# Criss-cross attention, fp32, on eight cores: own q and k projected from high and low fp32r parts, two lines of a group transposed on TensorE, four slots for the row sums

**Profiler page.** The page is one execution under the profiler, slowest core; times in us unless marked ns, Lnnn a source line. Parts: engine busy times, 40 slices in busy tenths (PEclk is TensorE's granted clock), DMA queues, the critical chain, the costliest instruction groups (busy, mean ns, idle before and its releaser), DMA issues.

```text
span 549.4 us, 9902 instructions; the slowest of 8 cores (544.4 to 549.4 us)
## 1 busy us (share of the span) xinstructions
PE 495.3 (90%) x2882; PEld 361.3 (66%) x2882; DVE 307.0 (56%) x629; ACT 190.4 (35%) x549; POOL 168.7 (31%) x140
## 2 busy tenths in 40 slices
PE   3997888889889887875899999999999999999996
PEld 2763555545546555532588888888888888888885
DVE  0534344444444443356666676777767666686763
ACT  0532323333323333323244433444234442344410
POOL 1000000000000000005266557555575556665470
PEclk9997999999989999977599999999999999999999
DMA  7999999999999999996627555775567655676312
GB/s 213 321 343 312 317 329 314 319 318 323 314 318 329 320 309 325 267 323 198 194 88 199 159 170 166 229 190 158 172 172 231 179 160 175 177 231 169 139 76 78
DMA packets 26697, 128.05 MB, mean 233 GB/s; under 512 B 3198, under 2 KB 3198, under 8 KB 16542
## 3 DMA queue, kind: packets, MB, share of 16 engines
q1 hardware_dynamic: 26646, 127.42, 75.5%
HBM read 93.78 MB, written 33.55 MB: 232 GB/s over the span
## 4 chain that ended last, share of the span: by engine, by line
PE 62%; DMA 29%; DVE 4%; issue 2%; SPq 1%; ACT 1%; DVEq 0%; ACTq 0%
DMA row_sums<-ost 28%; PE ps_y L844 11%; PE ps_y L846 11%; PE ps_y L845 11%; PE ps_t L834 5%; PE ps_y L732 4%; PE ps_e L758 3%; PE ps_z L792 3%; PE ps_z L819 3%; PE ps_z L817 3%; PE ps_z L818 3%; DVE ost L610 2%; PE ps_p L778 2%; PE ps_y L739 2%; DMA tiles<-x_rows 1%
## 5 line engine op out<-in xcount | busy, mean ns | idle before, releaser
L377 POOL TENSOR_TENSOR x_lo<-tiles,x_hi 128x512 fp32r<-128x512 f32 x64 | 82.6, 1292 | 117.4 <-ACT x_hi L462 117.4
L610 DVE COPY ost<-ps_z 128x512 f32<-128x512 f32 x64 | 41.5, 686 | 121.1 <-DMA row_sums<-ost 120.1
L844 PE MATMUL ps_y<-wv_hi,t_hi 128*128 128x512 f32 x256 | 105.9, 414 | 0.7 <-DVE t_lo L615 0.7
L792 PE MATMUL ps_z<-x_lines_in,pt_row 128*64 128x512 f32 x192 | 71.0, 689 | 34.4 <-DVE ost L610 34.3
L846 PE MATMUL ps_y<-wv_hi,t_lo 128*128 128x512 f32 x256 | 100.5, 393 | 0.0
L845 PE MATMUL ps_y<-wv_lo,t_hi 128*128 128x512 f32 x256 | 99.8, 390 | 0.0
L469 ACT ACTIVATE t_hi<-ps_t 128x512 fp32r<-128x512 f32 x64 | 38.1, 595 | 154.1 <-PE ps_t L834 154.0
L383 POOL TENSOR_TENSOR xb<-tiles,gbv 128x512 f32<-128x512 f32 x64 | 82.4, 1290 | 1.2 <-DVE ost L642 1.2
L389 POOL TENSOR_TENSOR wv_lo<-xb,wv_hi 128x512 fp32r<-128x512 f32 x4 | 5.2, 1312 | 245.2 <-ACT wv_hi L479 245.2
L732 PEld LDWEIGHTS ps_y<-tiles,wqk 128*128 128x128 f32 x256 | 48.2, 199 | 41.6 <-issue 36.1
L732 PE MATMUL ps_y<-tiles,wqk 128*128 128x256 f32 x256 | 67.0, 407 | 8.9 <-DMA tiles<-x_rows 8.9
(11 more groups left out here) (58 smaller groups left out, 634.1 us busy)
## 6 DMA issues: line engine op xcount, KB each, us to landing
tiles<-x_rows SPq DMA_DIRECT2D x31, 1024.0 KB, 15.7
x_lines_in<-x_lines SPq DMA_DIRECT2D x32, 768.0 KB, 17.6
row_sums<-ost SPq DMA_DIRECT2D x64, 256.0 KB, 11.3
tiles<-x_cols SPq DMA_DIRECT2D x16, 1024.0 KB, 9.4
tiles<-row_sums SPq DMA_DIRECT2D x15, 1024.0 KB, 8.4
out<-ost SPq DMA_DIRECT2D x15, 1024.0 KB, 6.3
tiles<-x_rows SPq DMA_DIRECT2D x4, 256.0 KB, 7.6
xb<-w_v SPq DMA_DIRECT2D x1, 1024.0 KB, 13.6
```

The source lines that it names most:

```text
L377: nc.gpsimd.tensor_tensor(x_lo[:, r, :], x_col(c, r), f32(x_hi[:, r, :]), ALU.subtract).then_inc(xcl_ok, 1)
L610: nc.vector.tensor_copy(ost[:, g.s, pair * C:(pair + 1) * C], ps_z[pair][:, :]).then_inc(zw_ok, 1)
L792: nc.tensor.matmul(ps_z[pair][second * WH:(second + 1) * WH, :], pt_row[:, g.s, r * WH:(r + 1) * WH], x_row(g, r), start=True, stop=True). ...
L844: nc.tensor.matmul(bank, t_hi[:, r, l], wv_hi[:, ck, :], start=ck == 0, stop=False)
```

**Old kernel.**

- time, median of 3 (us): 546.9 (546.47 to 547.66)
- the profiled execution's own time (us): 550.97
- its span, slowest core (us): 549.4 (cores 544.4 to 549.4)
- mean granted clock of TensorE, by core: 0.958 to 0.972
- busy, share of the span: TensorE, VectorE, ScalarE, GpSimd: 90%, 56%, 35%, 31%
- moved, and mean rate over the span: 128.05 MB, 233 GB/s
- chain that ended last: TensorE 62%, DMA 29% (28% is `row_sums<-ost`), VectorE 4%

**Reference program.**

```python
# x: (4, 512, 128, 128) fp32; Wq, Wk: (64, 512); Wv: (512, 512)
q = einsum('oc,bchw->bohw', Wq, x) + bq;  k = ... Wk, bk;  v = ... Wv, bv
energy_H = einsum('bchw,bciw->bhwi', q, k)      # along the column, diagonal masked to -inf
energy_W = einsum('bchw,bchj->bhwj', q, k)      # along the row
attn = softmax(concatenate([energy_H, energy_W], -1), -1)
attn_H, attn_W = attn[..., :128], attn[..., 128:]
out = einsum('bciw,bhwi->bchw', v, attn_H) + einsum('bchj,bhwj->bchw', v, attn_W)
return gamma[0] * out + x
```

**Patch.** The own half of a tile is rounded to fp32r on ScalarE and the remainder formed on GpSimd; three fp32r matmuls a block stand for one fp32 matmul. The weights are split once, at the start. Lines loaded from memory go from three to two, and two are transposed on TensorE, one kept by ScalarE and one by VectorE. The row sums take turns in four slots made of the same `ost`. The ring of transposed lines has three places of two lines for four places of one.

```diff
-LOADED = 3
+LOADED = 2
+TURNED = LINES - LOADED
-T_RING = 4
+T_RING = 3
+O_RING = 4
...
+            def own_high(g, ck=None):                      # ScalarE
+                if g.n == 0:
+                    act.wait_ge(x_first[ck], 16)
+                else:
+                    act.wait_ge(x_in[g.n % X_RING], ...)
+                wait(act, own_mm, g.n - 1)
+                nc.scalar.activation(own_part(x_hi, g, ck), own_tile(g, ck), ACT.Copy).then_inc(own_hi_ok, 1)
...
+            def own_low(g, ck=None):                       # GpSimd
+                pool.wait_ge(own_hi_ok, ck + 1 if g.n == 0 else g.n + CK)
+                nc.gpsimd.tensor_tensor(own_part(x_lo, g, ck), own_tile(g, ck), f32(own_part(x_hi, g, ck)),
+                                        ALU.subtract).then_inc(own_lo_ok, 1)
...
             def project_own(g):                            # TensorE
...
-                    nc.tensor.matmul(ps_y[g.s][:, 0:OWN]..., wqk[:, ck, :],
-                                     x_block(g, ck)[:, :, 0:WH], start=ck == 0, stop=ck == CK - 1)
+                    pe.wait_ge(own_lo_ok, ck + 1 if g.n == 0 else g.n + CK)
+                    nc.tensor.matmul(bank, wqk_hi[:, ck, :], own_part(x_hi, g, ck), start=ck == 0, stop=False)
+                    nc.tensor.matmul(bank, wqk_lo[:, ck, :], own_part(x_hi, g, ck), start=False, stop=False)
+                    last = nc.tensor.matmul(bank, wqk_hi[:, ck, :], own_part(x_lo, g, ck), start=False,
+                                            stop=ck == CK - 1)
+                last.then_inc(own_mm, 1)
...
+            nc.scalar.activation(wqk_hi[:, :, :], wqk[:, :, :], ACT.Copy).then_inc(wsplit, 1)
+            for ck in range(CK):
+                own_high(row(0), ck)
+            own_high(row(1))
             for g in range(-3, NR):                        # ScalarE's order
                 keep_lower(g + 2); exps(g + 1); pt_high(g + 1)
-                if third:
-                    keep_third(third)
+                for r in range(LOADED, LINES):
+                    if turn and turn.turned(r) % 2 == 0:
+                        keep_turned(turn, r)
+                if row(g + 5):
+                    own_high(row(g + 5))
...
             for g in range(-3, NR):                        # VectorE's order
...
                 if keep:
                     keep_own(keep)
+                for r in range(LOADED, LINES):
+                    if turn and turn.turned(r) % 2 == 1:
+                        keep_turned(turn, r)
...
             def keep_sums(g, pair):                        # VectorE
-                    wait(dve, stored[g.s], g.n // 2 * 32)
+                    wait(dve, sums_stored[g.n % O_RING], g.n // O_RING * 32)
...
                 if project:                                # TensorE's order
                     project_other(project)
-                    transpose_x(project, LOADED)
+                    for r in range(LOADED, LINES):
+                        transpose_x(project, r)
```

More of the change, by code:

```diff
@@ L90, in loads, with turned @@
         return self.n // ring + 1
+    def turned(self, r):
+        return self.n * TURNED + r - LOADED
     def all_line(self, r):
@@ L119, in criss_cross @@
         x_lines_in = sb("x_lines_in", [P, L_RING, LOADED * C])
-        x_third = sb("x_third", [P, T_RING, C])
+        x_turned = sb("x_turned", [P, T_RING, TURNED * C])
         x_hi = sb("x_hi", [P, LINES, C], F32R)
@@ L137, in criss_cross @@
         wqk = sb("wqk", [P, CK, P])
+        wqk_hi = sb("wqk_hi", [P, CK, P], F32R)
+        wqk_lo = sb("wqk_lo", [P, CK, P], F32R)
         wv_hi = sb("wv_hi", [P, CK, C], F32R)
@@ L176, in criss_cross @@
         last_in = sem("last_in")
+        sums_stored = [sem(f"sums_stored{i}") for i in range(O_RING)]
         stored = [sem(f"stored{i}") for i in range(2)]
@@ L183, in criss_cross @@
         wv_split = sem("wv_split")
+        wsplit = sem("wsplit")
+        own_hi_ok = sem("own_hi_ok")
+        own_lo_ok = sem("own_lo_ok")
+        own_mm = sem("own_mm")
         qk_mm = sem("qk_mm")
@@ L198, in criss_cross @@
         xt_mm = sem("xt_mm")
-        third_ok = sem("third_ok")
+        turned_ok = [sem(f"turned_ok{i}") for i in range(2)]
         z_mm = sem("z_mm")
@@ L219, in x_tile, with own_part, own_tile @@
             return tiles[:, g.n % X_RING, :]
+        def own_part(buffer, g, ck=None):
+            v = buffer[:, :, :].rearrange("p r n -> p (r n)")[:, g.s * CK * OWN:(g.s + 1) * CK * OWN]
+            v = v.rearrange("p (m n) -> p m n", n=WH)
+            return v if ck is None else v[:, ck * LINES:(ck + 1) * LINES]
+        def own_tile(g, ck=None):
+            v = x_tile(g).rearrange("p (m n) -> p m n", n=P)[:, :, 0:WH]
+            return v if ck is None else v[:, ck * LINES:(ck + 1) * LINES]
         def x_row(g, r):
-            if r == LOADED:
-                return x_third[:, g.n % T_RING, :]
+            if r >= LOADED:
+                return x_turned[:, g.n % T_RING, (r - LOADED) * C:(r - LOADED + 1) * C]
             return x_lines_in[:, g.n % L_RING, r * C:(r + 1) * C]
@@ L230, in x_col, with sums_out @@
             return tiles[:, x_col_slot(c), r * C:(r + 1) * C]
+        def sums_out(g, pair):
+            first = (g.n % O_RING * PAIRS + pair) * C
+            return ost[:, :, :].rearrange("p s n -> p (s n)")[:, first:first + C]
         def sums_slot(c):
@@ L243, in tile_done @@
             def tile_done(g):
-                sp.wait_ge(xt_mm, g.n + 1)
+                sp.wait_ge(xt_mm, (g.n + 1) * TURNED)
             def load_x(g):
@@ L276, in load_early_sums @@
                 tile_done(last_in_slot(sums_slot(c)))
-                for slot in range(2):
-                    sp.wait_ge(stored[slot], (NR - LATE) // 2 * 32)
+                for slot in range(O_RING):
+                    sp.wait_ge(sums_stored[slot], (NR - LATE - slot + O_RING - 1) // O_RING * 32)
                 for second in range(2):
@@ L286, in store_sums @@
                 sp.wait_ge(zw_ok, (g.n + 1) * PAIRS)
+                sums = ost[:, :, :].rearrange("p s (o a c) -> p (s o) a c", o=O_RING // 2, c=C)
                 for second in range(2):
@@ L290, in store_sums @@
                                  .rearrange("a (w c) -> w a c", c=C),
-                                 ost[second * WH:(second + 1) * WH, g.s, 0:PAIRS * C]
-                                 .rearrange("w (a c) -> w a c", c=C)).then_inc(stored[g.s], 16)
+                                 sums[second * WH:(second + 1) * WH, g.n % O_RING]
+                                 ).then_inc(sums_stored[g.n % O_RING], 16)
             def store_output(c, first, past, landed):
@@ L305, in late_sums @@
                         sp.dma_start(tiles[line:line + 1, sums_slot(c0), :],
-                                     ost[second * WH:second * WH + LINES, g.s,
-                                         pair * C:(pair + 1) * C]).then_inc(last_in, 16)
+                                     sums_out(g, pair)[second * WH:second * WH + LINES]).then_inc(last_in, 16)
             c0 = group(NR)
@@ L342, in _ @@
             tile_done(last_in_slot(sums_slot(group(NR + 1))))
-            for s in range(2):
-                sp.wait_ge(stored[s], NR // 2 * 32)
+            for slot in range(O_RING):
+                sp.wait_ge(sums_stored[slot], NR // O_RING * 32)
             load_sums(group(NR + 1))
@@ L358, in _ @@
             for s in range(2):
-                sp.wait_ge(stored[s], NR // 2 * 32 + NC // 2 * 16)
+                sp.wait_ge(stored[s], NC // 2 * 16)
             sp.wait_ge(tail_stored, 16)
@@ L390, in wv_low @@
                                         ALU.subtract).then_inc(wv_split, 1)
+            for ck in range(CK):
+                own_low(row(0), ck)
+            for g in range(1, NR):
+                own_low(row(g))
             for ck in range(CK):
@@ L407, in _ @@
         def _(act):
+            def own_high(g, ck=None):
+                if g.n == 0:
+                    act.wait_ge(x_first[ck], 16)
+                else:
+                    act.wait_ge(x_in[g.n % X_RING], (g.loads(X_RING) - (g.n % X_RING == 0)) * 16)
+                wait(act, own_mm, g.n - 1)
+                nc.scalar.activation(own_part(x_hi, g, ck), own_tile(g, ck), ACT.Copy).then_inc(own_hi_ok, 1)
             def keep_lower(g):
@@ L447, in pt_high, with keep_turned @@
                     nc.scalar.activation(pt_row[:, g.u % 2, :], ps_p[:, 0:OWN], ACT.Copy).then_inc(pth_ok, 1)
-            def keep_third(g):
-                act.wait_ge(xt_mm, g.n + 1)
+            def keep_turned(g, r):
+                act.wait_ge(xt_mm, g.turned(r) + 1)
                 wait(act, z_mm, (g.n - T_RING + 1) * LINES)
-                nc.scalar.activation(x_row(g, LOADED), ps_t[g.s][:, :], ACT.Copy).then_inc(third_ok, 1)
+                nc.scalar.activation(x_row(g, r), ps_t[0][:, :], ACT.Copy).then_inc(turned_ok[0], 1)
             def xc_high(c, r):
@@ L458, in xc_high @@
```

(43 more changed lines are left out.)

**Estimate beforehand.** The prediction took DMA bytes to bound the row stage, with TensorE close behind: 546.9 us less 22 us for the shorter group period, plus 1 us at the start, about 526 us, 80% between 519 and 536 us.

**Effect.** The edit saved 4.7% of the run time.

| | before | after |
|---|---|---|
| time, median of 4 (us) | 546.7 (546.3 to 547.7) | 521.0 (520.2 to 522.6) |
| ratio, 95% interval | | 0.9531 (0.9504 to 0.9559) |
| span of the profiled execution, slowest core (us) | 549.4 | 519.8 |
| busy, TensorE, VectorE, ScalarE, GpSimd | 90, 56, 35, 31% | 95, 66, 43, 47% |
| moved (MB) | 128.05 | 119.71 |

A forecast was written before the change was run, and what follows sets the result against it.

The forecast's parts named there:

- Cause: Row stage: full DMA engines set the pace; one loaded line less takes away 0.26 MB, 0.84 us a group, some 26 us.
- Stores and slots: Row stage: VectorE's 120.1 us wait for stores only shows the full queue; four slots alone would hand it to a load.
- TensorE's share: Row stage: TensorE comes to 6.6 to 7.0 us a group, so period 6.8 us and 22 us gained in all.
- TensorE's work before: Row stage before the change: TensorE is busy about 6.5 us a group.
- A second transposed line: Row stage, TensorE: adds 0.66 us a group, judged by the one line transposed before.
- The own projection: Row stage, TensorE: takes 1.99 us a group before; twelve fp32r matmuls would take 1.4 to 1.9 us.
- the splits on ScalarE and GpSimd: Row stage: about 1.2 us on ScalarE and 2.6 us on GpSimd a group, both off the path.
- Start: Kernel start: split weights and first tile cost 2 to 3 us, mostly hidden behind loads; 1 us charged.
- The way to the other side: Row stage: tiles land too late for ScalarE, period 7.8 us, time near 556 us; chance of slower 0.06.
- The column stage: The stage after the row stage: claimed to stay as it is.

**Why the prediction was right, and which terms were mis-sized.**

**Cause: right.** The forecast was that the row stage is paced by its bytes, and that one loaded line less, 0.26 MB of 2.36 MB a group, brings the gain. The main cause of the measured 25.7 us is this: 8.39 MB less in 32 groups. At the 315 GB/s that the kernel moves both before and after, that is an estimated 26.6 us. The pair of profiled executions lies 29.6 us apart; there the last row energies come after 249.4 us at 312 GB/s before and after 219.5 us at 315 GB/s now, so the slightly higher rate adds to the bytes. Run with that line alone, and with no other part of the change, the kernel took 0.9563 of the time before (0.9546 to 0.9580), against 0.9531 (0.9504 to 0.9559) for everything; with the line loaded again and all else of the change in place it was back at 546.1 us (one execution).

The Trainium skill, DMA: Bandwidth & Descriptors, section Specifications, puts the limit of memory traffic at about 358 GB/s per core. This case's windows of 100 us and more with a DMA share of 0.99 or above, in kernels that load all their lines, show 314 to 327 GB/s on the cores shown here, below that limit, so the measured rate was the one to reckon with.

**Stores and slots: right.** The forecast read VectorE's 120 us of waiting for stored sums as the full queue and not as a cause. With four slots alone the kernel took 545.4 us against at least 547.3, and the waiting went to the loads; the full change with two slots instead of four took 523.1 us.

**TensorE's share: mis-sized.** The prediction held that TensorE comes to 6.6 to 7.0 us a group and eats some of the 26 us, for a period of 6.8 us and 22 us in all; the range held the time, 526 forecast against 521. In fact TensorE needs 6.34 us a group, and with the waits at the end the groups come 6.41 us apart on average (198.7 us in 31 intervals), against 7.48 before. In the profiled pair the row stage shortened by 33.1 us and ended 29.9 us sooner, where 22 less 1 were forecast. Three terms were mis-sized, two of them because lengths were taken that overlap the next group of instructions. TensorE's work before was put at 6.5 us from its busy share; in the first groups of the kernel before, when loads were still ahead, energies start 6.21 us apart:

```profile
22.00 0.65 PE L762 MATMUL ps_e<-k_row,q_row 64*64 64x128 f32 x8
28.21 0.65 PE L762 MATMUL ps_e<-k_row,q_row 64*64 64x128 f32 x8
```

A second transposed line was charged with 0.66 us, the length of the first; from start to start one line takes 0.58 us and two take 1.02, so 0.44 more. The own projection was put at 1.99 us before, and from start to start it is 1.83; as it is subtracted, this one error made the forecast period smaller. After the change it is 1.53 us, inside the forecast's 1.4 to 1.9. The sum is 6.21 + 0.44 - 0.30 = 6.35 us, and 6.34 was measured. (The Trainium skill, FP8 and Floating Point Precision, section TensorE Precision Notes, has a full fp32 product as four passes through the array. By that count, and with one pass for each fp32r product, three of them are an estimated three quarters of the time; the trace has 1.53 / 1.83 = 0.84.)

**What the fp32r projection is worth: overlooked.** The forecast took the period of a group from two limits, bytes and TensorE, as if the slower set each group. The runs show a sum over the stage instead. TensorE may run ahead at 6.34 us a group, but the loads of the 32 groups, of Wv and of the first columns share one queue, and it must wait for the last of them: 2.9 and 3.1 us before the sums of two of the last groups. With the projection in fp32 again groups came 6.64 us apart, the last row energies started at 219.8 instead of 219.5 us, and the kernel took 521.5 us with a ratio of 0.949 (0.945 to 0.954). So the splits on ScalarE and GpSimd, 1.1 and 2.4 us a group, cost nothing beyond the start and bring nothing that could be measured here. Taking both the fp32r projection and the slots out left 0.9563 for 0.9531, at most a few us, which the intervals don't separate from nothing. (Against the kernel with fp32 projection and four slots, 0.9445 to 0.9541, the interval with two slots, 0.9546 to 0.9580, is just clear, so the slots may be worth something there.)

**Start: mis-sized.** Forecast were 2 to 3 us, of which 1 us would stay. The first energies start 3.2 us later than before, and the second 5.7 us later; with the fp32 projection the same two start 1.2 and 1.5 us later. Loads run on meanwhile, with a DMA share of 0.91 in the first 30 us against 0.89 before. How much of the delay stays in the time was not measured apart.

**The way to the other side: did not come.** It was that ScalarE, which wants a tile two iterations sooner, stands for it in each group. ScalarE's splits of the tiles waited 8.4 us for loads in the whole run. The column stage stayed as it was, as forecast (274.6 for 274.9 us).

**Open.** How much more a further cut of bytes brings: with another 256 KB less a group the kernel took 516.8 us, 4 us or 2% less depending on whether times or ratios are compared. Whether the fp32r projection pays once transfers leave room is shown on the average core, in all four executions of each (510.8 to 511.8 against 514.0 to 514.7 us), but not in the time, which the slowest core sets.

**What to carry to other kernels.**

Where a stage keeps its DMA engines full, count bytes per step first: the gain was close to bytes over the measured rate (26.6 us estimated, 25.7 between the medians, 29.6 in the profiled pair), and the wait that the profile named (stores, two slots) moved elsewhere when it was taken away alone. Read what an engine needs for a step from start to start in a stretch where it doesn't wait; busy shares and sums of lengths overstated it, here by 0.3 to 0.7 us in 6.3. Beside a full queue the faster engine here only reached the queue's end sooner, so look for its gain at the last step of the stage, not in the period.

**What the runs showed of the hardware.**

TensorE's granted clock was 0.97 in the row stage before (60 to 190 us), where it stood idle 15% of the time, and 1.00 after, where it had no gap; in the passage, idle or waiting for a quarter of 220 to 245 us, its mean fell to 0.60, which is the lower of its two levels (1.2 of 2.4 GHz) for most of that stretch:

```profile
220.00:245.00 25.00, 19.00 (x63) 11.07 (x60) 11.86 (x27) 8.08 (x25) 9.86 (x8) 0.60 0.59 173
```

A wait of TensorE costs more than its length. After the 2.9 us in which it stood for a load, four matmuls of 512 columns had a length of 1.97 us, and 1.08 us a group later; the granted clock was 0.50 from 208.8 to 210.7 us and 1.00 from 216.5 to 218.4 us.

A DMA share of 1.0 does not by itself say that bytes bind. With 256 KB less a group the share of the slowest core stayed at 0.99 while the rate fell from 325 to 289 GB/s and TensorE was busy 128.5 of 130 us; 289 GB/s is a group's 1.84 MB in TensorE's 6.34 us.
